# A small gather with zero indices ahead of the real gathers, and the diagonal's marks behind it

## What was changed

GpSimd first zeroes a 128 x 1 index tile, then `own_block`; it then sends an indirect DMA that gathers row 0 of `cond` (four int32) into each of 128 partitions of a scratch that nobody reads. The four memsets that write the ones into `own_block` come after it, and then the real gathers. VectorE's wait for the marks moves from before `rows_sb` into `diagonal`. GpSimd waits for the small gather's landing before its accumulating DMAs.

```diff
+        first_row = sb("first_row", [P, 1], i32)
+        unused_row = sb("unused_row", [P, 2 * NH], i32)
...
+        zeroed = sem("zeroed")
+        trial_in = sem("trial_in")
...
         def gpsimd_program(pool):
+            nc.gpsimd.memset(first_row[:], 0).then_inc(zeroed, 1)
             nc.gpsimd.memset(own_block[:], 0.0).then_inc(blocks_marked, 1)
+            pool.wait_ge(zeroed, 1)
+            nc.gpsimd.indirect_dma_start(
+                out=unused_row[:], out_offset=None, in_=cond,
+                in_offset=bass.IndirectOffsetOnAxis(ap=first_row[:], axis=0),
+            ).then_inc(trial_in, 16)
             pool.wait_ge(blocks_marked, 1)
             for b in range(NB):
                 nc.gpsimd.memset(own_block[b * C:(b + 1) * C, b:b + 1], 1.0).then_inc(blocks_marked, 1)
...
+            pool.wait_ge(trial_in, 16)
             low_down(0)
...
             def diagonal(groups):
 
                 half, shape = groups.start // GH, [P, groups.stop - groups.start, NB, D]
+                dve.wait_ge(blocks_marked, 1 + NB)
                 dve.wait_ge(transposed, half + 1)
...
             dve.wait_ge(cond_in, 16)
-            dve.wait_ge(blocks_marked, 1 + NB)
             nc.vector.tensor_tensor(rows_sb[:], cond_sb[:, 0:NH], cond_sb[:, NH:2 * NH], ALU.add).then_inc(rows_done, 1)
```

## The computation

```python
def reference(x, itok, cond_weights, w_gate, w_up, w_down):   # x: 32 x 32 x 256
    w = cond_weights[itok]                        # 32 of 200 matrices, each 32 x 32
    y = einsum('bct,bcd->bdt', x, w)
    h = silu(y @ w_gate) * (y @ w_up)             # 256 -> 1024
    h = keep_the_two_largest_magnitudes_of_every_four(h)
    return x + h @ w_down                         # 1024 -> 256
```

## The kernel as it stood

| | |
|---|---|
| time, median of 3 | 79.34 us |
| profiled execution | 79.38 us |
| its span | 78.1 us |
| TensorE busy | 73.9 us (95%) |
| VectorE busy | 62.4 us (80%) |
| ScalarE busy | 42.0 us (54%) |
| GpSimd busy | 8.1 us (10%) |
| granted TensorE clock | 1.0 |

### Its profile

The page is one execution under the profiler, slowest core; times in us unless marked ns, Lnnn a source line. Parts: engine busy times, 40 slices in busy tenths (PEclk is TensorE's granted clock), DMA queues, the critical chain, the costliest instruction groups (busy, mean ns, idle before and its releaser), DMA issues.

```text
span 78.1 us, 1015 instructions
## 1 busy us (share of the span) xinstructions
PE 73.9 (95%) x362; PEld 59.5 (76%) x362; DVE 62.4 (80%) x92; ACT 42.0 (54%) x62; POOL 8.1 (10%) x17
## 2 busy tenths in 40 slices
PE   5968999999999999999999999999999999999970
PEld 2318888888888888888888888888888888888860
DVE  0006875699879999599999979999999999996370
ACT  6122863879453375599897759879370320830000
POOL 3550000000000013000713100005300000000000
PEclk9999999999999999999999999999999999999999
DMA  0835989995910003900099991001996000001533
GB/s 1 235 135 145 313 240 311 336 417 164 415 50 0 0 0 67 201 0 0 0 199 199 199 199 21 4 0 34 201 187 115 0 0 0 8 0 73 195 134 134
DMA packets 4565, 9.64 MB, mean 123 GB/s; under 512 B 560, under 2 KB 2864, under 8 KB 4304
## 3 DMA queue, kind: packets, MB, share of 16 engines
q1 hardware_dynamic: 3488, 6.16, 23.3%
q0 software_dynamic: 928, 3.28, 22.0%
q10 hardware_dynamic: 144, 0.13, 0.5%
HBM read 5.38 MB, written 1.05 MB: 82 GB/s over the span
## 4 chain that ended last, share of the span: by engine, by line
PE 89%; DMA 6%; DVE 1%; issue 1%
PE banks L573 52%; PE banks L615 28%; PE banks L558 4%; DMA h<-in_table,rows_sb 4%; PE banks L585 4%; DMA cond_sb<-in_cond 2%; PE banks L544 1%; DVE gate_raw L451 1%; DVE h L368 1%; DVE rows_sb L456 0%
## 5 line engine op out<-in xcount | busy, mean ns | idle before, releaser
L573 PE MATMUL banks<-y_hl,up_hl 128*128 128x512 f32 x96 | 24.2, 389 | 0.0
L615 PE MATMUL banks<-h_hl,down_hl 128*128 128x512 f32 (+1 forms) x102 | 22.0, 376 | 0.0
L573 PE MATMUL banks<-y_hl,gate_hl 128*128 128x512 f32 x84 | 21.4, 390 | 0.0
L615 PEld LDWEIGHTS banks<-h_hl,down_hl 128*128 128x128 f32 x102 | 18.5, 188 | 3.6
L573 PEld LDWEIGHTS banks<-y_hl,up_hl 128*128 128x128 f32 x96 | 18.0, 188 | 3.8
L573 PEld LDWEIGHTS banks<-y_hl,gate_hl 128*128 128x128 f32 x84 | 15.7, 188 | 3.2
L262 ACT ACTIVATE silu<-banks 128x512 f32<-128x512 f32 x16 | 9.6, 597 | 11.2 <-PE banks L573 10.9
L400 DVE TENSOR_TENSOR h<-banks,silu 128x512 f32<-128x512 f32 x12 | 8.3, 688 | 3.7 <-ACT silu L262 3.6
L283 ACT ACTIVATE h_hl<-h 128x1024 fp32r<-128x1024 f32 (+1 forms) x8 | 6.7, 841 | 3.9 <-DVE h L436 3.9
L436 DVE SCALAR_TENSOR_TENSOR h<-count,h 128x512 f32<-128x512 bf16 x12 | 7.9, 687 | 0.1
L269 ACT ACTIVATE x_sb<-h 128x512 f32<-128x512 f32 x8 | 4.9, 626 | 1.7 <-DVE h L400 1.7
(11 more groups left out here) (38 smaller groups left out, 67.9 us busy)
## 6 DMA issues: line engine op xcount, KB each, us to landing
h_hl<-h POOLq DMA_DIRECT2D x4, 512.0 KB, 6.1
x_sb<-in_x SPq DMA_DIRECT2D x2, 512.0 KB, 4.1
up_raw<-in_w_up SPq DMA_DIRECT2D x4, 256.0 KB, 4.4
down_raw<-in_w_down SPq DMA_DIRECT2D x1, 1024.0 KB, 7.7
gate_raw<-in_x_t SPq DMA_DIRECT2D x1, 1024.0 KB, 6.0
down_hl<-down_raw POOLq DMA_DIRECT2D x2, 512.0 KB, 4.9
gate_raw<-in_w_gate SPq DMA_DIRECT2D x3, 256.0 KB, 4.2
out<-gate_raw SPq DMA_DIRECT2D x3, 256.0 KB, 2.3
```

What stands on the lines that cost most here:

```text
L573: last = nc.tensor.matmul(dst, w_hl[w][:, s, q, k, j], y_hl[:, m, half, k], start=i == 0, stop=i == len(terms) - 1)
L615: last = nc.tensor.matmul(bank[:, begin:end], down_hl[:, s, q, j, k * P:(k + 1) * P], h_hl[:, u, m, j, begin:end], start=(q, j, m, s) == f ...
```

## On the chip

Run time went up by 0.62%.

The changed kernel takes 79.84 us (median, 79.73 to 81.45), the kernel before 79.33 us in the same measurement: a ratio of 1.0062, 95% interval 1.005 to 1.0074, so slower by about 0.5 us.

What follows compares the result with a forecast made beforehand. The prediction took the serial chain from cond through the first gather to TensorE's first real matmul as the bound. A start +0.3 us late less 0.19 us saved gave about +0.1 us: 79.45 us, range 79.1 to 79.8 us.

Steps and rivals of the forecast that it cites:

- The gather's path bounds the kernel, and a shift reaches the end one to one: Serial chain from cond through VectorE's rows and GpSimd's first gather to TensorE's first real matmul; any shift reaches the end.
- The first use costs 0.19 us, and the small gather pays it: On GpSimd, if 1.19 against 1.00 us is first use, idle time pays it and the real gather lands 0.19 us sooner.
- The small gather would run from about 1.2 to 2.35 us: On GpSimd, zeroing ends near 0.9 us, 0.3 us of issue follows, then the small gather runs over these times.
- The marks cost 0.53 us behind it, and 0.3 us of issue follows: On GpSimd, marks end near 2.9 us; after issue the real gather starts near 3.2 us, not 2.88 us.
- The sum: +0.3 us for the late start, -0.19 us for the shorter gather: At the first real gather on GpSimd, lateness less the first-use saving makes about +0.1 us.
- The risk that the small gather disturbs the load of x: The small gather's packets take time from loading x, which would give 79.7 us; no separate chance given.
- The rival that a small gather would be shorter: On GpSimd, 16-byte rows shorten the small gather; real gather still starts near 2.88 us, giving 79.15 us; no separate chance.

## Looking back

### Why the prediction was wrong: the small gather starts at 1.60 us and not at 1.2 us

The forecast was 79.45 us, slower by 0.1 us; 79.84 us was measured. The main cause of the measured loss of about 0.5 us is that GpSimd was still busy with the small gather and the four marking memsets when the row numbers were ready, so that the first real gather started at 3.50 us instead of 2.88 us. Moving only the four memsets behind the real gathers took the loss away (ratio to the kernel before 0.9991, 0.9972 to 1.001), and holding GpSimd with plain memsets for as long brought it without any small gather (1.0066, 1.004 to 1.0091).

Point by point:

- *The gather's path bounds the kernel, and a shift reaches the end one to one.* Right, within 0.1 us: the first real matmul moved from 6.22 to 6.51 us (+0.29), the last output from 75.74 to 76.10 us (+0.36). Against the kernel before, the first real gather's end moved by +0.43 us in the changed kernel, +0.11 without the small gather, +0.12 with the marks ahead of it, +0.02 with the marks behind the real gathers and +0.58 with memsets in its place; the mean span at full clock moved by +0.35, +0.02, +0.16, -0.04 and +0.55 us (against 78.13 us in 30 executions of the kernel before).
- *The first use costs 0.19 us, and the small gather pays it.* Right. In the three kernels that send the small gather ahead, the first real gather occupied GpSimd for 1.00 us, and in the three that don't for 1.19 to 1.20 us.
- *The small gather would run from about 1.2 to 2.35 us.* This is the step that failed. Its 1.19 us was right (with it the forecast's own end is 2.39 us), but it started at 1.60 us: 0.71 us idle behind the zeroing, and not the 0.3 us that stands between the two gathers of the kernel before. In the kernel before, any such start-up lay in the 1.44 us in which GpSimd waited for the rows, so no row showed it. The wait for the zeroing is not what took the 0.71 us: with memsets in the place of the small gather, the first of them, behind the same wait, started at 0.97 us. What GpSimd does in this time stays open. This term alone was 0.4 us too small.
- *The marks cost 0.53 us behind it, and 0.3 us of issue follows.* They took 0.60 us, and the gap behind them was 0.15 us, together 0.75 us where 0.83 us was forecast, which gave 0.1 us back. The real gather's start was forecast at 3.2 us and was 3.50 us.
- *The sum: +0.3 us for the late start, -0.19 us for the shorter gather.* Measured +0.62 at the gather's start, -0.19 in the gather, and -0.14 from its end to the transposition. This last term is not a gain that can be put down to the change: over the six profiles that stretch was 1.51 to 1.82 us (1.65 before, and 1.60 with the marks moved behind).
- *The risk that the small gather disturbs the load of x.* It took 4.0 us in the changed kernel's profile, and 3.7 us with the same small gather and the marks moved behind, as before. No loss came from it.

The Trainium skill, page "Perfetto Trace Analysis", section "DMA Instruction — SWDGE (GPSIMD)", says that the profile's end of such an instruction is the moment at which the last descriptor is written, not the end of the transfer. This trace agrees: the gather's bar ended at 4.50 us, and the transposition that waited for the data started at 6.01 us. The rival that a small gather would be shorter fell in the trace: with 128 indices each, the first gather of a kernel took 1.19 us for rows of 16 bytes and 1.19 to 1.20 us for rows of 512 bytes.

One part stays open. At full clock the time minus the span was 1.31 us on average for the kernel before (30 executions beside the four experiments), 1.37 us for the changed kernel as well as for the one without its small gather, and 1.33 to 1.36 us for the other three. So up to about 0.06 us of the loss may lie outside the span, and the kernel without the small gather has it too; the changed kernel was measured at another time than these 30, and what makes the difference was not tried.

### What to carry to other kernels

A warming instruction is free only if it ends, with its start-up, before the real one could start: 0.71 + 1.19 + 0.30 us did not fit ahead of the rows, even with nothing else behind it, and won back just 0.19 us. Small work that has to share that engine belongs ahead of the warming instruction, where the engine is starting up anyway (the marks delayed it by 0.10 us there), or behind the real one, if it is still in time for its reader (the marks ended at 5.89 us there, and the diagonal started at 6.20 us); between the two, it is on the path. Both orders took the loss away or most of it, but neither was faster than the kernel without any small gather: ratios of 1.0016 (0.9997 to 1.0035) and 0.9991 (0.9972 to 1.001). And a wait in the profile can hide a start-up: the gap between two equal instructions that follow each other is no measure of the gap ahead of the first.

### What the runs showed of the hardware

- Consecutive indirect DMAs of 128 indices occupied GpSimd for 1.19, 1.00 and 0.94 us when the first was the small one (1.19, 1.00 and 0.95 us with the marks ahead of it). A pause of 0.30 us stood between two that followed each other directly, in all six profiles. In the three kernels without the small one, the first two took 1.19 to 1.20 and 1.00 us.
- The first indirect DMA started at 1.60 us when the engine had been idle since 0.89 us, and at 1.70 us when it had been busy to 1.47 us. So the 0.71 us of idle time is not an added cost behind the last memset: all but 0.10 us of the marks' 0.53 us fitted into it.
- In the profiled execution of the kernel with 13 memsets in place of the small gather, TensorE stood idle for 1.15 us after its warm-up matmuls, and its granted clock was 1.00 until 8 us, 0.50 (1.2 GHz) from 9 to 10 us and 1.00 again (2.4 GHz) from 12 us. The windows of TensorE in that kernel (stretch, its length, busy time and matmuls, granted clock, DMA share, GB/s) and its chain:

```profile
7.00:8.00 1.00, 1.00 (x33) 1.00 0.51 138
8.00:9.00 1.00, 1.00 (x9) 0.69 0.87 304
9.00:10.00 1.00, 1.00 (x5) 0.50 0.92 258
10.00:12.00 2.00, 2.00 (x7) 0.55 0.86 225
12.00:14.00 2.00, 2.00 (x10) 1.00 0.98 327
```

```profile
7.83 1.48 PE banks L570 x8
9.30 3.96 PE banks L597 x12
```

The same 8 and 12 matmuls took 1.09 and 2.77 us in the changed kernel at full clock, so that stretch alone cost 1.6 us. In the changed kernel's profile the idle time ahead of the first real matmul was 0.60 us, in that of the kernel before 0.99 us, and in both the clock stayed at 1.00. That the longer idle time brought the lower clock is not shown.
